# Sixteen turns in the body of the loop, in place of four, in a four-layer graph network

## The edit

One constant is changed, the number of turns in the body of the loop.

```diff
-UNROLLED = 4
+UNROLLED = 16
```

## The computation

```python
for layer in (L0, L1, L2, L3):
    h = maximum(layernorm(x), 0)
    x = x + layer(h, adj)
# L0: 8-head attention, mask = adj or adj.T or diagonal, then layernorm, feed-forward
#     256 -> 1024 -> 256 with relu, layernorm
# L1: relu(h @ W_upd + (adj.T @ (h @ W_msg)) / degree + bias)
# L2: 4 heads, scores = leaky_relu(e_src[i] + e_dst[j]) by edge type, masked softmax,
#     relu(attention @ h + bias) + h, layernorm per head
# L3: 8-head attention, mask = adj > 0, output projection
```

## Where the time went without the edit

| what | value |
|---|---|
| median of 3 runs | 4434.55 us (4432.88 to 4437.97) |
| profiled execution, its time | 4434.65 us |
| its span | 4432.6 us |
| mean granted TensorE clock | 0.984 |
| TensorE busy | 4297.7 us (97%) |
| VectorE busy | 3136.2 us (71%) |
| ScalarE busy | 2819.6 us (64%) |
| GpSimd busy | 1006.5 us (23%) |
| queues that bring instructions (q8, q14) | 4.34 MB and 3.83 MB |

### Profiler output for the unedited kernel

One profiled execution on the slowest core, in us unless ns is written; L12 is line 12 of the kernel. 1 busy time (PEld: TensorE's weight loads), 2 busy tenths in 40 slices (PEclk: granted clock), 3 DMA queues, 4 the chain that ended last, 5 costly groups with the idle time before them and its releaser, 6 DMA issues.

```text
span 4432.6 us, 105421 instructions
## 1 busy us (share of the span) xinstructions
PE 4297.7 (97%) x28810; PEld 3355.5 (76%) x28810; DVE 3136.2 (71%) x13319; ACT 2819.6 (64%) x8326; POOL 1006.5 (23%) x974
## 2 busy tenths in 40 slices
PE   5899999999999999999999999999999999999986
PEld 4677777777777777777777777777777777777764
DVE  2667777777777777777777777777777777777763
ACT  2466666666666666666666666666666666666653
POOL 1222222222222222222222222222222222222210
PEclk7999999999999999999999999999999999999997
DMA  2010110110110110110110110110110110110000
GB/s 80 27 33 21 32 35 21 33 35 21 33 35 21 33 35 21 33 35 21 33 35 21 33 35 21 33 35 21 33 35 21 33 35 21 33 35 21 28 20 10
DMA packets 126364, 132.37 MB, mean 30 GB/s; under 512 B 7744, under 2 KB 124480, under 8 KB 125504
## 3 DMA queue, kind: packets, MB, share of 16 engines
q1 hardware_dynamic: 125632, 124.20, 8.7%
HBM read 107.40 MB, written 16.78 MB: 28 GB/s over the span
## 4 chain that ended last, share of the span: by engine, by line
PE 89%; DVE 5%; issue 3%; ACT 1%; POOL 1%; DVEq 0%; DMA 0%; SPq 0%; POOLq 0%; ACTq 0%
PE bank_B L477 27%; PE bank_A L477 17%; PE bank_D L477 17%; PE bank_C L477 9%; PE bank_D L587 5%; PE bank_A L587 5%; PE bank_C L587 3%; PE bank_B L517 1%; PE bank_D L602 1%; PE bank_A L602 1%; PE bank_A L517 1%; DVE pr_C L837 1%; PE bank_C L517 1%; PE bank_C L687 1%; PE bank_A L507 1%
## 5 line engine op out<-in xcount | busy, mean ns | idle before, releaser
L436 ACT ACTIVATE pr_A<-pr_A,nmax_A 128x256 f32<-128x256 f32 x1024 | 508.3, 501 | 113.1 <-DVE nmax_A L781 113.1
L436 ACT ACTIVATE pr_D<-pr_D,nmax_D 128x256 f32<-128x256 f32 x1024 | 507.4, 501 | 2.3 <-DVE nmax_D L781 2.3
L781 DVE CUSTOM_DVE_ANT_0 pr_D<-bank_D,mask_D 128x256 f32<-128x256 f32 x1024 | 373.1, 420 | 174.3 <-PE bank_D L477 171.1
L477 PE MATMUL bank_B<-w_s,ffT 128*128 128x256 f32 x2048 | 490.3, 382 | 0.0
L477 PE MATMUL bank_B<-hT_B,w_s 128*128 128x256 f32 x2048 | 483.2, 384 | 0.0
L781 DVE CUSTOM_DVE_ANT_0 pr_A<-bank_A,mask_A 128x256 f32<-128x256 f32 x1024 | 378.8, 421 | 92.0 <-PE bank_A L477 90.4
L477 PEld LDWEIGHTS bank_B<-w_s,ffT 128*128 128x128 f32 x2048 | 379.0, 190 | 74.4 <-issue 25.9
L477 PEld LDWEIGHTS bank_B<-hT_B,w_s 128*128 128x128 f32 x2048 | 376.2, 191 | 65.3 <-issue 20.9
L441 ACT ACTIVATE pT_D<-bank_D 128x512 f32<-128x512 f32 x512 | 301.8, 589 | 187.4 <-PE bank_D L587 184.1
L319 POOL TENSOR_TENSOR rstd_B<-var_B,power 128x2 f32<-128x2 f32 x192 | 136.2, 710 | 1049.8 <-DVE var_B L731 1049.8
L587 PE MATMUL bank_D<-ident,pr_D 128*128 128x128 f32 x2048 | 310.5, 280 | 32.2 <-issue 12.4
(11 more groups left out here) (166 smaller groups left out, 9388.8 us busy)
## 6 DMA issues: line engine op xcount, KB each, us to landing
adji_A<-adj SPq DMA_DIRECT2D x64, 256.0 KB, 2.7
xin_A<-x SPq DMA_DIRECT2D x64, 256.0 KB, 2.9
adji_B<-adj SPq DMA_DIRECT2D x64, 256.0 KB, 3.7
xin_B<-x SPq DMA_DIRECT2D x64, 256.0 KB, 3.9
adji_C<-adj SPq DMA_DIRECT2D x64, 256.0 KB, 3.9
adji_D<-adj SPq DMA_DIRECT2D x64, 256.0 KB, 3.9
out<-xo SPq DMA_DIRECT2D x64, 256.0 KB, 2.2
w_s<-w SPq DMA_DIRECT2D x2, 1024.0 KB, 8.7
```

What stands on the lines that cost most here:

```text
L436: nc.scalar.activation(pr[s][:, h % GROUP, t, :], pr[s][:, h % GROUP, t, :], ACT.Exp, scale=-1.0, bias=nmax[s][:, h, t:t + 1], accum_out=r ...
L477: return nc.tensor.matmul(o, lhsT, rhs, start=start, stop=stop, **k)
L781: V.tensor_tensor_reduce(pr[s][:, h % GROUP, t, :], b[h % 2][:, t, :], mask[s][:, t, :], -1.0, HUGE, ALU.add, ALU.min, nmax[s][:, h, t:t + ...
```

## On the chip

The kernel needs nearly the same time, 0.28% less.

| | median us | lowest to highest | ratio to before (95%) |
|---|---|---|---|
| before, 11 runs | 4435.74 | 4432.5 to 4439.62 | |
| after, 11 runs | 4423.96 | 4420.41 to 4426.78 | 0.9972 (0.9963 to 0.9981) |

The kernel gained 11.8 us. The forecast was 20.3 us (4414 us, 4408 to 4422 us), so the measured time lies 2 us above the upper end of the range. The profiled execution after has a span of 4419.2 us, against 4432.6 us before.

A forecast was written before the change was run, and what follows sets the result against it. TensorE, busy 97% of the span, was taken to bound the kernel. Eleven returns fewer at 1.85 us make 20.3 us, and 4434.55 - 20.3 = 4414 us, with 4408 to 4422 us as the range.

The forecast's parts named there:

- Fewer returns to the head of the loop make the kernel faster: At the loop's head: returns fall from 13 to 2; eleven fewer at 1.85 us save 20.3 us; chance of faster 0.95.
- The price of a return: Turn crossing from one trip to the next: 67.88 us against about 66 without a return, so 1.7 to 1.9 us each.
- The stop of 3.15 us: On the chain, in a turn crossing between trips: one return, seen as 3.15 us in which TensorE has nothing to wait for.
- All turns without a return have the beat of before, so only returns count: Straight and looped turns: same beat, about 66 us, so writing out eight turns more gives nothing by itself.
- a spread among the sixteen copies: Turns in the longer body: the sixteen copies may spread a little, a few microseconds.
- The straight turns of before show no sign of it: Written-out turns before the loop: no stop from instructions arriving late, as their beat is that of the loop.
- The two returns that are left cost what the thirteen did: The 2 returns after the change: summed at an unchanged price, though longer bodies may add a few microseconds.
- The way to a slower kernel, a stop in each of 55 turns: Turns 8 to 63: longer body not brought in ahead of TensorE, 78 us more, 4512 us; chance of slower 0.02.

## Looking back

### Why the prediction was right in its sign and short in its size

**Fewer returns to the head of the loop make the kernel faster: right, and the main cause of the gain.** VectorE's stop at the head of the loop came 13 times before (37.1 us in all) and twice after (4.7 us). With 32 turns in the body, where no engine returns, the kernel took 4414.29 us (0.996 of before), and the 57 turns from turn 7 to turn 64 took 3769.26 us, 19.9 us less than before. The price of a return, put at 1.7 to 1.9 us from the turns of before, was sound for the eleven that went. Take the two kernels in which VectorE's arithmetic for edge types above 1 (a body of some 250 instructions in step `edges`, never executed with this data and jumped over in every turn) is left out: with four turns in the body the 57 turns took 3787.42 us, with sixteen 3768.07 us, which is 19.35 / 11 = 1.76 us a return.

**The stop of 3.15 us was read as TensorE's: wrong.** It begins with VectorE's branch at the end of the loop's body and ends with VectorE's next instruction. TensorE stops at a return too, but only for about 1 us (12.4 us in 13 waits before). The price came out right all the same, as it was taken from the length of the turns and not from this row; but the misreading turned the search for further stops to the wrong engine.

**Where the sum fell short.** Over the 57 turns the forecast comes to 55 turns of 66.064 us (the mean of the 44 turns without a return before) and two of 67.88 us, 3769.3 us; they took 3776.75 us, 7.5 us more. Of these, 2.5 us lie in the two turns with a return, 3.4 us in three slow turns without one, and 1.6 us in the other 52 turns at 0.03 us each, which were not followed. The last 1 us of the 8.5 us that the gain fell short by isn't in these turns, and wasn't traced.

**All turns without a return have the beat of before, so only returns count: wrong, and 5.0 of the 7.5 us.** This was the step that failed. The prediction named a spread among the sixteen copies as possible, but put it at nothing in its sum. One turn of each trip of sixteen took 67.15 to 67.20 us in place of about 66.0 us. There VectorE is the engine that stops. Its jump over the never-taken body stops it in each of the 64 turns, in the kernel before too, for 2.7 to 3.0 us; with the body left out it is 0.13 to 0.47 us. In most turns that is hidden, because VectorE then waits about 3.18 us for TensorE's product in any case. In the slow turns a second stop follows a few instructions further on: one addition started 1.23 us late, though its data were there, and TensorE got its next work late. Moved by 32 instructions, this second stop came in the next turn and one instruction later; in straight code of 32 turns it came too (67.11 us); with the jump made short it never came.

**The straight turns of before show no sign of it: wrong, the sign was in the trace of before.** The prediction looked at the written-out turns 6 and 7 (66.03 and 66.17 us). Turn 5, written out as well, took 67.27 us, and VectorE's addition behind the jump waited 4.45 us there, where it waited 3.08 us one turn earlier. Two copies with a good place say nothing of sixteen with other places.

**The two returns that are left cost what the thirteen did: wrong, by 69.22 + 69.07 - 2 x 67.88 = 2.5 us.** Behind the return VectorE stopped for 2.79 us, ran a few instructions, and stopped again for 1.72 us. With VectorE's code moved by 32 instructions and nothing else changed, the second stop was gone and these turns took 68.40 us, of which 0.56 and 0.45 us were another stop behind the jump that had moved into them. With the never-taken body left out they took 67.26 and 67.45 us. So a return has no fixed price: it cost between about 1.2 and 3.1 us in these kernels. The place of the code is one reason. It is not the only one, as the thirteen returns of before, all to one place, already spread from 1.2 to 2.7 us with the length of VectorE's stop (2.76 to 3.77 us); why that length varies was not settled.

**The main cause of the missing gain is VectorE's stops beside the returns, and one run shows it.** With sixteen turns and the never-taken body left out, the kernel took 4411.44 us, 0.9951 of before, or 21.7 us on 4435.7 us: what had been forecast for the change alone (20.3 us). The same body left out with four turns gave a ratio of 0.9996, which can't be told from 1. Of the 3776.75 - 3768.07 = 8.7 us between the two kernels of sixteen turns, 138.29 - 134.71 = 3.6 us lie in the two turns with a return, 201.54 - 198.32 = 3.2 us in the three slow turns, and the remaining 1.9 us are spread over 52 turns. Leaving the body out also moves VectorE's code, so the 3.6 us can't be put down to the short jump alone.

**What VectorE waits for is its instructions.** The profile of the engines says only "issue", but the packets of the instruction queue q14 (8,192 bytes each) stand at each stop. In the kernel before one starts 0.93 to 1.19 us behind the branch in all 64 turns, and VectorE goes on 1.77 to 2.01 us behind its start; in the second stops VectorE goes on about 1.7 us behind one (1685.70 to 1687.42 us in the first slow turn, 2041.15 to 2042.87 us behind the first return). That these packets are VectorE's is taken from their times, as their records name no engine. The Trainium skill, page "Runtime: NRT & Kernel Launch", section "Instruction fetch mechanics", says that an engine brings its next block of instructions while it executes the present one, strictly in order, and that a taken branch to a target outside of what it holds forces it to wait for that block. The runs here agree: over all runs the stops were 2.7 to 3.5 us at the long jump, 2.7 to 3.8 us at a return, and 0.5 to 2.6 us where execution went on a few instructions behind one of them. The same section of the Trainium skill's page gives blocks of 16 KiB. Here the queue q8 moved 4.06 MB in 248 packets, 16.4 KB each, but q14 moved 3.75 MB in 458, 8.2 KB each, and VectorE went on after one of them, which speaks for pieces of 8 KiB there.

**The way to a slower kernel, a stop in each of 55 turns, didn't come.** VectorE did stop at its jump in every turn, but already before the change, and behind a wait that hides it. Of the 48 turns in the loop three had a stop that cost time without a return, 3.4 us in all where 78 us had been priced.

### What to carry to other kernels

Before a loop is unrolled for its returns, price one return from the beat of the turns, but look for the engine that stops on every engine that feeds the bottleneck, and expect the stops at other places once the code lies elsewhere. A never-taken branch with a long body inside of a loop costs nothing in work, but the jump over it stopped VectorE for 2.7 to 3.0 us each time here. As long as a wait of that length follows, nothing is lost; in a copy that is placed badly a second stop comes and costs a microsecond. Leaving the body out of the unrolled kernel took 8.7 us from these 57 turns, where the unrolling itself had taken 12.4 us. A difference of a few microseconds between two versions of a long program can come from the position of its code alone, so the turns are compared one by one before it is put down to the edit.

### What was not expected of the hardware

- The jump over some 250 instructions stopped VectorE in every turn and was mostly harmless: the stop of 2.7 to 3.0 us is hidden in VectorE's wait for TensorE that follows, which is 3.18 us long in the turns of the loop. In the kernel after the longest stop at the jump was 3.25 us, and the wait was 3.32 us there, only 0.14 us more. The stops that made a turn about 1 us longer were the second ones, a few instructions further on.
- Of two kernels that differ by 32 semaphore instructions at the very start of VectorE's program, the longer one took 3772.07 us from turn 7 to turn 64 and the shorter one 3776.75 us.
- Straight code with constants and looped code with waits computed from a register have the same beat within 0.1 us a turn (66.08 us in the straight kernel without the long jump, 66.06 us in the turns without a return of the looped one), though the profiled run has 88,910 instructions in place of 102,695.
